# Own products take their signs before the integers; the Pool engine joins the first product's integers

### Which function is being tuned?

```python
def act_qdq(x):
    qmax = 2.0 ** (ACT_BITS - 1) - 1.0
    scale = jnp.maximum(jnp.max(jnp.abs(x)) / qmax, 1e-12)
    return jnp.clip(jnp.round(x / scale), -qmax - 1.0, qmax) * scale
...
x = act_qdq(x)
up = act_qdq(x @ lpbq_dequant(w_up).T)
gate = act_qdq(x @ lpbq_dequant(w_gate).T)
sig = fixed_qdq_u16(jax.nn.sigmoid(gate))
gate = act_qdq(gate * sig)
o = act_qdq(gate * up)
return o @ lpbq_dequant(w_down).T
```

### What does the change do?

Four things are done. The first 640 tokens (`PQ_CUT`) of chunk 0 are turned into integers by VectorE and the other 384 by Pool, as a float32 sum with the large constant, whose lower 16 bits the product then reads. The product of the two sign tiles moves from VectorE to Pool. VectorE multiplies the own tokens' products by the signs after the fifth maximum is joined. The integers of the own tokens are then taken in one pass over all three chunks, with the constant subtracted in two passes, in place of three and three. One small scale product moves up between the second and third chunk product.

```diff
+            pool.wait_ge(inv_ready, 3)
+            g.tensor_scalar(gq_wide[:, 0, PQ_CUT:T], act3[:, 0, PQ_CUT:T], qs[:, 3, 1:2], MAGIC, ALU.mult, ALU.add
+                            ).then_inc(pq_pool, 1)
+            pool.wait_ge(sgn_g_ready, 1)
+            pool.wait_ge(u_own_ready, 1)
+            g.tensor_tensor(out=sgn[:, :, :], in0=sgn[:, :, :], in1=sgn_u[:, :, :], op=ALU.mult).then_inc(sgn_ready, 1)
...
             for c in range(FC0):
-                pe.wait_ge(o_ready, FC0 + c + 1)
+                if c < 2:
+                    pe.wait_ge(o_ready, FC0 + c + 1)
                 i = mm(ps[:, 0, 0:D], o_own[:, c, :], wdT[:, c, :], start=(c == 0), stop=(c == FC0 - 1))
...
-                dve.wait_ge(pq_dve if c == 0 else pq_act, 1 if c == 0 else c)
+                if c == 0:
+                    dve.wait_ge(pq_dve, 1)
+                    dve.wait_ge(pq_pool, 1)
+                    integers = gq_wide[:, 0, :].bitcast(i16).rearrange("p (t k) -> p t k", k=2)[:, :, 0]
+                else:
+                    dve.wait_ge(pq_act, c)
+                    integers = pq[:, c, :]
...
-            to_integers(pq[:, 0, :], act3[:, 0, :], 3).then_inc(pq_dve, 1)
+            to_integers(gq_wide[:, 0, 0:PQ_CUT], act3[:, 0, 0:PQ_CUT], 3, MAGIC).then_inc(pq_dve, 1)
...
             up_product(1)
             dve.wait_ge(dve_done, n)
+            v.tensor_scalar(qs[:, 3, 2:3], qs[:, 3, 0:1], 1.0 / SIG_STEPS, sg, ALU.mult, ALU.mult)
             n = mark(guard(4, FC0, qs[:, 4, 3:4]))
             up_product(2)
...
             join_max(4, FC0)
-            dve.wait_ge(sgn_g_ready, 1)
-            dve.wait_ge(u_own_ready, 1)
-            v.tensor_tensor(sgn[:, :, :], sgn[:, :, :], sgn_u[:, :, :], ALU.mult).then_inc(sgn_ready, 1)
-            link(v.tensor_scalar(qs[:, 3, 2:3], qs[:, 3, 0:1], 1.0 / SIG_STEPS, sg, ALU.mult, ALU.mult))
+            dve.wait_ge(sgn_ready, 1)
+            n = mark(v.tensor_tensor(act3[:, :, 0:P], act3[:, :, 0:P], sgn[:, :, :], ALU.mult))
             v.tensor_scalar(qs[:, 4, 4:5], qs[:, 3, 2:3], qs[:, 2, 2:3], None, ALU.mult)
             link(global_max(4))
...
-            for c in range(FC0):
-                to_integers(o_own[:, c, :], act3[:, c, 0:P], 4, MAGIC).then_inc(own_ready, 1)
-            dve.wait_ge(sgn_ready, 1)
-            for c in range(FC0):
-                dve.wait_ge(own_ready, c + 1)
-                v.scalar_tensor_tensor(out=o_own[:, c, :], in0=o_own[:, c, :], scalar=MAGIC, in1=sgn[:, c, :],
-                                       op0=ALU.subtract, op1=ALU.mult).then_inc(o_ready, 1)
+            dve.wait_ge(dve_done, n)
+            link(to_integers(o_own[:, :, :], act3[:, :, 0:P], 4, MAGIC))
+            for chunks_of in (slice(0, 1), slice(1, FC0)):
+                v.tensor_scalar(o_own[:, chunks_of, :], o_own[:, chunks_of, :], MAGIC, None, ALU.subtract
+                                ).then_inc(o_ready, 1)
```

More of the change, by code:

```diff
@@ L150, in xattn_ffn_two_layers @@
         u_own_ready, sg_ready = sem("u_own_ready"), sem("sg_ready")
-        gq_pool, gq_act, gabs_ready, sig_ready, uq_ready, pq_dve, pq_act = (
-            sem("gq_pool"), sem("gq_act"), sem("gabs_ready"), sem("sig_ready"), sem("uq_ready"), sem("pq_dve"), sem("pq_act"))
+        gq_pool, gq_act, gabs_ready, sig_ready, uq_ready, pq_dve, pq_pool, pq_act = (
+            sem("gq_pool"), sem("gq_act"), sem("gabs_ready"), sem("sig_ready"), sem("uq_ready"), sem("pq_dve"), sem("pq_pool"), sem("pq_act"))
         p_ready, sgn_g_ready, sgn_ready, o_ready, down_ps = (sem("p_ready"), sem("sgn_g_ready"), sem("sgn_ready"),
                                                           sem("o_ready"), sem("down_ps"))
-        own_ready, bout_added = sem("own_ready"), sem("bout_added")
+        bout_added = sem("bout_added")
         ctx_step, ctxT_hi_ready, ctx_split = sem("ctx_step"), sem("ctxT_hi_ready"), sem("ctx_split")
@@ L191, in hi_by_vector @@
             return u == 1 and t < NB - 1
+        PQ_CUT = 5 * P
         def cols(h):
@@ L1025, in up_product @@
             def up_product(c):
-                dve.wait_ge(pq_dve if c == 0 else pq_act, 1 if c == 0 else c)
+                if c == 0:
[5 more added lines that the diff above has]
+                    integers = pq[:, c, :]
                 dve.wait_ge(uq_ready, c + 1)
-                v.tensor_tensor_reduce(out=act3[:, c, :], in0=pq[:, c, :], in1=uq_abs[:, c, :], scale=1.0, scalar=0.0,
+                v.tensor_tensor_reduce(out=act3[:, c, :], in0=integers, in1=uq_abs[:, c, :], scale=1.0, scalar=0.0,
                                        op0=ALU.mult, op1=ALU.max, accum_out=amax[:, 4, c:c + 1]).then_inc(o_ready, 1)
-            to_integers(pq[:, 0, :], act3[:, 0, :], 3).then_inc(pq_dve, 1)
+            to_integers(gq_wide[:, 0, 0:PQ_CUT], act3[:, 0, 0:PQ_CUT], 3, MAGIC).then_inc(pq_dve, 1)
             n = mark(v.tensor_scalar(qs[:, 3, 3:4], qs[:, 1, 3:4], qs[:, 3, 1:2], SIG_STEPS, ALU.mult, ALU.mult))
```

### What does the profiler show before the change?

One profiled execution on the slowest core, in us unless ns is written; L12 is line 12 of the kernel. 1 busy time (PEld: TensorE's weight loads), 2 busy tenths in 40 slices (PEclk: granted clock), 3 DMA queues, 4 the chain that ended last, 5 costly groups with the idle time before them and its releaser, 6 DMA issues.

```text
span 112.2 us, 1875 instructions; the slowest of 8 cores (110.9 to 112.2 us)
## 1 busy us (share of the span) xinstructions
PE 102.1 (91%) x678; PEld 87.1 (78%) x678; DVE 81.6 (73%) x230; ACT 65.6 (58%) x134; POOL 21.2 (19%) x36
## 2 busy tenths in 40 slices
PE   5986999979899999897979999999999998999991
PEld 5973769878688898895957667777777497999990
DVE  5886687898999999899509939957766763383432
ACT  5003789485986999990054079694462810865740
POOL 7070008900398300000115400000000002100000
PEclk9999999999999999999999999999999999999999
DMA  3999999999600000000000000000000000000000
GB/s 93 177 292 331 294 328 339 327 330 307 251 9 6 3 0 0 0 0 6 0 0 3 0 0 0 0 0 6 0 0 0 0 0 0 0 0 0 6 0 23
DMA packets 1704, 8.78 MB, mean 78 GB/s; under 512 B 192, under 2 KB 576, under 8 KB 1312
## 3 DMA queue, kind: packets, MB, share of 16 engines
q1 hardware_dynamic: 1552, 8.61, 24.8%
q10 hardware_dynamic: 144, 0.07, 0.2%
HBM read 8.61 MB, written 0.07 MB: 77 GB/s over the span
## 4 chain that ended last, share of the span: by engine, by line
PE 54%; DVE 23%; DMA 6%; issue 5%; ACT 5%; POOL 4%; SPq 1%; DVEq 0%; ACTq 0%
PE ps L590 7%; DMA ctxT<-ctxT_dram 6%; PE ps L598 6%; DVE max_cols L1072 4%; PE ps L312 4%; PE ps L529 3%; PE ps L530 3%; PE ps L531 3%; DVE act L1003 3%; PE ps L520 3%; PE ps L521 3%; PE ps L522 3%; DVE amax L981 3%; POOL xs L269 3%; PE ps L443 2%
## 5 line engine op out<-in xcount | busy, mean ns | idle before, releaser
L312 PE MATMUL ps<-ones 128*128 128x128 f32 x230 | 29.9, 290 | 1.3 <-POOL minus_half L241 1.3
L312 PEld LDWEIGHTS ps<-ones 128*128 128x128 f32 x230 | 29.1, 206 | 1.4 <-POOL minus_half L241 1.3
L787 ACT ACTIVATE E<-ps 128x512 f32<-128x512 f32 x16 | 9.7, 604 | 7.3 <-PE ps L522 6.6
L1081 DVE TENSOR_TENSOR P_lo<-E,P_hi 128x512 fp32r<-128x512 f32 x16 | 10.9, 689 | 4.1 <-ACT P_hi L789 3.9
L250 POOL TENSOR_TENSOR rstd<-mv,minus_half 128x4 f32<-128x4 f32 (+1 forms) x4 | 3.2, 798 | 51.7 <-DVE mv L824 51.7
L801 ACT ACTIVATE hid<-ps,small 128x128 f32<-128x128 f32 x32 | 9.1, 369 | 4.4 <-PE ps L590 4.4
L1072 DVE TENSOR_REDUCE max_cols<-ps 128x1 fp32r<-128x1024 f32 x8 | 9.4, 1216 | 2.8 <-PE ps L486 2.8
L590 PE MATMUL ps<-x4T,w 128*128 128x128 f32 x64 | 8.6, 278 | 0.4 <-ACT x4T L797 0.4
L598 PE MATMUL ps<-w,hid 128*128 128x128 f32 x64 | 8.3, 275 | 0.0
L590 PEld LDWEIGHTS ps<-x4T,w 128*128 128x128 f32 x64 | 7.8, 192 | 0.6 <-ACT x4T L797 0.6
L981 DVE TENSOR_REDUCE amax<-ps 128x1 f32<-128x512 f32 x12 | 7.9, 686 | 0.0
(11 more groups left out here) (193 smaller groups left out, 205.9 us busy)
## 6 DMA issues: line engine op xcount, KB each, us to landing
w<-w_dram SPq DMA_DIRECT2D x2, 2048.0 KB, 22.6
watt<-watt_dram SPq DMA_DIRECT2D x1, 1792.0 KB, 13.6
wf<-wf_dram SPq DMA_DIRECT2D x1, 576.0 KB, 8.2
xs<-x_dram SPq DMA_DIRECT2D x2, 256.0 KB, 3.9
b<-b_dram SPq DMA_DIRECT2D x1, 512.0 KB, 26.0
ctxT<-ctxT_dram SPq DMA_DIRECT2D x1, 384.0 KB, 7.2
ctx<-ctx_dram SPq DMA_DIRECT2D x1, 384.0 KB, 14.2
small<-small_dram SPq DMA_DIRECT2D x1, 88.0 KB, 14.0
```

The lines of the kernel that those rows point to most:

```text
L312: mm(ps[:, bank, 0:P], ones[:, :], ones[:, :], start=True, stop=True)
L787: i = af(E[:, t, :], o, ACT.Exp, scale=SM_SCALE)
L1081: v.tensor_tensor(P_lo[:, t, :], E[:, t, :], P_hi[:, t, :].bitcast(fp32), ALU.subtract).then_inc(lo_dve, 1)
```

### How fast was the old version?

| | |
|---|---|
| time, median of 3 runs | 113.88 us (113.51 to 114.1) |
| profiled execution, its own time | 113.99 us |
| span of its slowest core (core 6) | 112.2 us |
| spans of the 8 cores | 110.9 to 112.2 us |
| busy: PE / DVE / ACT / POOL | 102.1 / 81.6 / 65.6 / 21.2 us |
| chain that ended last: PE / DVE / ACT / POOL | 54% / 23% / 5% / 4% |

### What did the forecast say?

VectorE and the spread of the maximum were taken as one chain, so savings there reach the end in full: 0.22 + 0.13 + 0.05 - 0.12 = 0.28 us saved, giving 113.6 us, range 113.1 to 114.0.

### Did it help?

New time over old: 1.008, so slower.

The changed kernel takes 114.84 us (median; 114.69 to 115.16) against 113.99 us for the kernel before in the same comparison: a ratio of 1.008 with a 95% interval of 1.0056 to 1.0104, so it is slower by 0.8%, about 0.9 us. The profiled execution takes 114.88 us, its slowest core (core 1) 112.8 us.

A forecast was written before the change was run, and what follows sets the result against it.

The forecast's parts named there:

- Pool's sign product ... has the second and third product to hide behind.: Chunk products: the sign tiles' multiply on Pool, about 0.9 us by estimate, runs behind VectorE's second and third product.
- The first product was to start 0.05 us earlier: Chunk 0: VectorE's share falls from 0.75 to 0.5 us; the first product starts near 47.0 in place of 47.06.
- The reduction of the fifth maximum was to start 0.22 us earlier: Tail: with the small scale product moved away, the reduction starts near 51.60 in place of 51.82, 0.22 us saved.
- The moved scale product was priced at 0.12 us: Between the chunk products: the small scale product costs about 0.12 us there, its pitch.
- The integers of the own tokens were to save 0.13 us as one pass: Tail, first integers to last product: 0.43, 0.05 and 0.32, so 0.80 in place of 0.93 us.
- The strongest way to the other side: Float32 in SBUF slows Pool and VectorE: first product waits until 47.6, sign product follows fifth maximum; ends near 114.2 us.
- the two Pool passes that the prediction took its price from: Chunk 0: Pool's 1024 columns take 2.23/2 = 1.12 us, so its 384 need at least 0.42, more likely 0.5.

### Why was the prediction wrong?

The forecast was 113.6 us, 0.28 us saved; measured was a kernel slower by 0.8% (ratio 1.008, interval 1.0056 to 1.0104), about 0.9 us. The main cause is that the two pieces of work given to Pool, the product of the two sign tiles and a share of chunk 0's integers, do not run beside VectorE's work: where both engines read SBUF in these forms, one waits until the other's whole instruction is done. VectorE's third chunk product took 1.83 us in place of 1.22, and its first product started 0.34 us later. Without Pool's sign product (the own products then take the gate's signs only) the kernel took 114.16 us, a ratio of 1.0019; with chunk 0's integers all on VectorE it took 114.56, a ratio of 1.0043; with both taken off Pool it took 113.88, a ratio of 0.9992. So the two account for all of the loss.

- "Pool's sign product ... has the second and third product to hide behind." This step failed, and it was the dearest: 0.61 us. The sign product was done well before its result was wanted (50.50 us, against a join at 51.70). But it had waited behind the second product, then got its turn, and VectorE's third product could not run beside it: it ended 1.09 us after the sign product did, and took 1.83 us in place of 1.22. The prediction's sum had no term for this. Without the sign product the third product took 1.22 again. With a second multiply of the same size on Pool the third product was not stretched further; the second multiply waited its turn and took 1.81 us, and the next VectorE multiply grew from 0.55 to 0.91.
- The first product was to start 0.05 us earlier, since VectorE's 640 columns and Pool's 384 would be done side by side. It started 0.34 us later. Pool's pass took 0.95 us, not 0.5, and its rows fit a wait for VectorE's pass, which ended 0.46 us before it; with that pass left out Pool's took 0.59 us and the first product started 1.21 us after the reduction of the fourth maximum. A split without the wait would thus have gained about 0.1 us, by estimate from this and the 1.32 of the kernel before. With all 1024 columns on VectorE (0.75 us) the first product started 1.32 us after that reduction, as before the change, against 1.66 with the shared work.
- The reduction of the fifth maximum was to start 0.22 us earlier, with the small scale product out of its way. It did: 0.73 us after VectorE joined the partial maxima, in place of 0.95.
- The moved scale product was priced at 0.12 us in its new place, between the second and third product: from the first to the third product 0.13 us more was measured.
- The integers of the own tokens were to save 0.13 us as one pass. They saved nothing: 1.46 us against 1.45 from the reduction of the fifth maximum to the last product. The pass of 384 columns took 0.61 us, not 0.43. The estimate was drawn from a pass over 1024 adjacent columns and from three passes over 128, but this pass reads three pieces of 128 out of rows of 1024; 640 adjacent columns took 0.55 us in the same kernel. That the pieces are the reason was not tried.

The strongest way to the other side that the prediction named, Pool and VectorE slowing each other over float32 in SBUF, comes near to what happened, but its price was too small: 114.2 us against 114.84. Its form was another too. The first product was late as it said, by 0.34 us where it had about 0.5. But the sign product was not late; it made VectorE late, in a product that reads 16-bit integers.

The Trainium skill, page "SBUF — State Buffer", section "Who interferes with whom", states that a VectorE instruction with two SBUF inputs contends with a GpSimd instruction that reads SBUF, that one in a two-port mode contends as well, and that the one which issues first holds the shared ports for the whole instruction. The traces agree on the turns: the product with two inputs from SBUF went from 1.22 to 1.83 us beside one Pool multiply, and no further beside two. That ports are what is fought over, or in which mode VectorE's pass of 640 columns ran, no run here shows.

The trace of the kernel before has rows that fit the same turn in small, in a stretch that the prediction did not look at. Pool adds 128x512 twice; the first time VectorE multiplies two SBUF tiles as it starts, and Pool's addition takes 1.58 us in place of 1.26, on all eight cores. It also comes first after 8.79 us without work on Pool, and no run separates the two. VectorE, then Pool, in the kernel before:

```profile
17.20 0.53 DVE L879 TENSOR_TENSOR wf_i<-wf,wf_rs 128x384 int16<-128x384 f32 x1
```

```profile
17.27 1.58 POOL L269 TENSOR_TENSOR xs<-xs,cosr 128x512 f32<-128x512 f32 x1 [8.79 <-DVE cosr L899]
18.82 0.82 POOL L265 TENSOR_TENSOR wf<-wf,wf_s 128x384 f32<-128x384 f32 x1
19.61 1.26 POOL L269 TENSOR_TENSOR xs<-xs,cosr 128x512 f32<-128x512 f32 x1
```

By contrast the two Pool passes that the prediction took its price from (2.23 us for two) ran from 35.35 us on, beside VectorE's reductions from PSUM:

```profile
35.46 3.07 DVE L981 TENSOR_REDUCE amax<-ps 128x1 f32<-128x512 f32 x5
```

That price was taken in a stretch where VectorE read PSUM, and used in one where it reads SBUF.

### What carries over to other kernels?

Work moved to Pool is only free if VectorE, while it runs, does nothing that takes turns with it: here a Pool multiply, which takes 0.82 us for this size elsewhere in the kernel, held up a VectorE product by 0.61 us, although Pool's result was ready over a microsecond before it was wanted. So price such a move as if the Pool instruction stood in VectorE's own queue where VectorE works on SBUF, which is an upper price here (0.82 against the measured 0.61), and take the duration of a Pool pass from a stretch where VectorE does the same kind of work as at the new place. Splitting one short pass between the two engines cost more (1.66 us to the first product) than leaving it all on VectorE (1.32 us).

### What did the runs show of the hardware?

- The wait does not show as idle time: it is inside the busy time of the instruction that waits (1.83 against 1.22 us for the product, 0.95 against 0.59 for Pool's pass), so a row's own duration has to be compared with the same form elsewhere.
- Where products follow each other on VectorE, with only two scalar instructions between (0.11 us from the end of the second to the start of the third), a Pool multiply that comes during one of them gets its turn before the next product; the next one pays. It did so in all eight cores of the changed kernel, where the third product took 1.82 to 1.83 us and the second 1.22.
- A pass of 384 columns on Pool, with only a 128x1 scale product of VectorE beside it, took 0.59 us, where 1024 columns take 1.12: the time fell less than the columns.
